# A gating stage with its small tensors in PSUM, and the elu parts moved between the first y blocks

## What was changed

- The vector length is made as one power of -1/2 on GpSimd from (variance x 128) / (variance + eps), and likewise the length of sim's columns, in place of a root on GpSimd and a guard and reciprocal on VectorE.
- The cosines, the largest logits (top8), the total, its inverse, sim_unit and the exponentials (gexp) lie in PSUM and not in SBUF.
- The four small operations of gate_logits become two over all tiles, and gate_argument stands ahead of find_idle.
- The low half of the linear weights (lin_low) is one operation on GpSimd, ahead of w3_low, and no longer three on VectorE.
- ScalarE casts xt_high(0), the linear weights, xt_high(1) and then w3; gate_exp stands after w3_high(1) and not after w3_high(3).
- ScalarE's four elu parts stand alternately with y_scale(0, 1), (0, 2), (0, 4) and (0, 5); VectorE's elu(0) follows y_add(0, 6), and elu(1) follows y_add(1, 0).
- TensorE has fewer warm-up products, and project(1) stands before y(0, 0).

```diff
...
         a_ps, b_ps, c_ps, d_ps = g_ps = [ctx.enter_context(nc.psum_tensor(f"g_ps{n}", [P, 512], F32))
                                          for n in range(4)]
+
+        small = [0, NT * E, NT * E + 8 * NT, NT * E + 9 * NT, NT * E + 10 * NT,
+                 (NT + 1) * E + 10 * NT]
+        cosines, top8, total, total_inv, sim_unit = (out_ps[:, a:b] for a, b in zip(small, small[1:]))
+        cosines, top8 = (t.rearrange("p (i n) -> p i n", i=NT) for t in (cosines, top8))
+        gexp = b_ps[:, 0:NT * E].rearrange("p (i n) -> p i n", i=NT)
+
         def banks(i):
             return y_ps if i == NT - 1 else (c_ps, d_ps, b_ps)
...
             g.memset(warm_bf[:, :], 1.0).then_inc(ones_set, 1)
             g.memset(ones[:, :], 1.0).then_inc(ones_set, 1)
-            g.memset(half[:, :], 0.5)
             g.memset(neg_half[:, :], -0.5).then_inc(halves_set, 1)
             g.memset(v_ones[:, :, :, :, :], 1.0).then_inc(v_set, 1)
...
                 pool.wait_ge(var_ready, n + 1)
                 g.tensor_tensor(rstd[:, tiles], var_eps[:, tiles], neg_half[:, tiles], ALU.pow).then_inc(rstd_ready, 1)
-            def sim_root():
-
-                pool.wait_ge(sim_norm_read, 1)
-                g.tensor_tensor(sim_n[:, 1:2], sim_n[:, 0:1], half[0:E, 0:1], ALU.pow).then_inc(sim_root_ready, 1)
-
-            def deviation_sum():
-
-                pool.wait_ge(var_sum_ready, 1)
-                g.tensor_tensor(dev_sum[:, :], var_sum[:, :], half[:, :], ALU.pow).then_inc(dev_sum_ready, 1)
+            def sim_inverse():
+
+                pool.wait_ge(sim_guarded, 1)
+                g.tensor_tensor(sim_n[:, 1:2], sim_n[:, 0:1], neg_half[0:E, 0:1], ALU.pow).then_inc(sim_inv_ready, 1)
+
+            def length_inverse():
+
+                pool.wait_ge(ratio_step, 2)
+                g.tensor_tensor(length_inv[:, :], ratio[:, 1, :], neg_half[:, :], ALU.pow).then_inc(length_ready, 1)
+
+            def lin_low():
+
+                pool.wait_ge(lin_hi_ready, 1)
+                g.tensor_tensor(lin_lo[:, :], lin_w, lin_hi[:, :], ALU.subtract).then_inc(lin_lo_ready, 1)
             def w3_low(n):
...
             inverse_deviation(0)
-            sim_root()
+            sim_inverse()
             inverse_deviation(1)
-            deviation_sum()
+            length_inverse()
+            lin_low()
             w3_low(0)
             w3_low(1)
...
             act.wait_ge(gate_loaded, 16)
             a_.activation(sig[:, 0, :], gates, ACT.Exp, scale=-1.0).then_inc(gates_exp, 1)
-            act.wait_ge(lin_loaded, 16)
-            a_.activation(lin_hi[:, :], lin_w, ACT.Copy).then_inc(lin_hi_ready, 1)
+
+            def lin_high():
+
+                act.wait_ge(lin_loaded, 16)
+                a_.activation(lin_hi[:, :], lin_w, ACT.Copy).then_inc(lin_hi_ready, 1)
             def cast_masks():
                 act.wait_ge(out_w_loaded, 16)
...
             def gate_exp():
                 act.wait_ge(gate_arg_ready, 1)
-                a_.activation(gexp[:, :, :], gate_sb[:, 0, :, :], ACT.Exp).then_inc(gate_exp_ready, 1)
+                a_.activation(gexp, gate_arg[:, :, :], ACT.Exp).then_inc(gate_exp_ready, 1)
             def elu_exp(n):
...
             xt_high(0)
+            lin_high()
+            xt_high(1)
             w3_high(0)
-            xt_high(1)
             w3_high(1)
+            gate_exp()
             w3_high(2)
             w3_high(3)
-            gate_exp()
+            y_scale(0, 1)
             elu_exp(0)
+            y_scale(0, 2)
             elu_relu(0)
+            y_scale(0, 4)
             elu_exp(1)
-            y_scale(0, 1)
-            y_scale(0, 2)
+            y_scale(0, 5)
             elu_relu(1)
-            y_scale(0, 4)
-            y_scale(0, 5)
             v_high()
             y_scale(0, 7)
...
                 dve.wait_ge(mv_ready, (n + 1) * NT // 2)
                 v.tensor_scalar(var_eps[:, tiles], mv[:, tiles, 1], LN_EPS, None, ALU.add).then_inc(var_ready, 1)
-            def sum_variance():
-                dve.wait_ge(mv_ready, NT)
-                v.tensor_scalar(var_sum[:, :], mv[:, :, 1], float(D), None, ALU.mult).then_inc(var_sum_ready, 1)
+            def variance_inverse():
+
+                dve.wait_ge(var_ready, 2)
+                v.reciprocal(var_inv[:, :], var_eps[:, :]).then_inc(var_ready, 1)
+
+            def length_squared():
+
+                dve.wait_ge(var_ready, 3)
+                v.scalar_tensor_tensor(out=ratio[:, 0, :], in0=mv[:, :, 1], scalar=float(D), in1=var_inv[:, :],
+                                       op0=ALU.mult, op1=ALU.mult).then_inc(ratio_step, 1)
+
+            def length_guard():
+                dve.wait_ge(ratio_step, 1)
+                v.tensor_scalar(ratio[:, 1, :], ratio[:, 0, :], NORM_EPS * NORM_EPS, None, ALU.max).then_inc(ratio_step, 1)
             def sim_square():
                 dve.wait_ge(gate_loaded, 16)
                 v.tensor_tensor(sim_sq[:, :], sim, sim, ALU.mult).then_inc(sim_sq_ready, 1)
-            def sim_norm():
+            def sim_guard():
                 dve.wait_ge(sim_norm_ready, 1)
-                v.tensor_copy(sim_n[:, 0:1], y_ps[2][0:E, 0:1]).then_inc(sim_norm_read, 1)
+                v.tensor_scalar(sim_n[:, 0:1], y_ps[2][0:E, 0:1], NORM_EPS * NORM_EPS, None, ALU.max)\
+                 .then_inc(sim_guarded, 1)
             def sigmoid_sum():
                 dve.wait_ge(gates_exp, 1)
...
                 dve.wait_ge(sig_step, 1)
                 v.reciprocal(sigmoid[:, :], sig[:, 1, :]).then_inc(sig_step, 1)
-            def sim_guard():
-
-                dve.wait_ge(sim_root_ready, 1)
-                v.tensor_scalar(sim_n[:, 2:3], sim_n[:, 1:2], NORM_EPS, None, ALU.max).then_inc(sim_step, 1)
-
-            def sim_inverse():
-                dve.wait_ge(sim_step, 1)
-                v.reciprocal(sim_n[:, 3:4], sim_n[:, 2:3]).then_inc(sim_step, 1)
-
             def sim_diagonal():
-                dve.wait_ge(sim_step, 2)
-                v.tensor_scalar(sim_diag[:, :], ident[0:E, 0:E], sim_n[:, 3:4], None, ALU.mult).then_inc(sim_diag_ready, 1)
+                dve.wait_ge(sim_inv_ready, 1)
+                v.tensor_scalar(sim_diag[:, :], ident[0:E, 0:E], sim_n[:, 1:2], None, ALU.mult).then_inc(sim_diag_ready, 1)
             def normalise(i):
                 dve.wait_ge(rstd_ready, i // (NT // 2) + 1)
...
             def sim_scale():
                 dve.wait_ge(sim_inverse_ready, 1)
-                v.tensor_tensor(sim_unit[:, :], sim, y_ps[2][:, 0:E], ALU.mult).then_inc(sim_step, 1)
+                v.tensor_tensor(sim_unit, sim, y_ps[2][:, 0:E], ALU.mult).then_inc(sim_step, 1)
             def sim_high():
-                dve.wait_ge(sim_step, 3)
-                v.tensor_copy(sim_hi[:, :], sim_unit[:, :]).then_inc(sim_hi_ready, 1)
+                dve.wait_ge(sim_step, 1)
+                v.tensor_copy(sim_hi[:, :], sim_unit).then_inc(sim_hi_ready, 1)
             def sim_low():
                 dve.wait_ge(sim_hi_ready, 1)
-                v.tensor_tensor(sim_lo[:, :], sim_unit[:, :], sim_hi[:, :], ALU.subtract).then_inc(sim_ready, 1)
+                v.tensor_tensor(sim_lo[:, :], sim_unit, sim_hi[:, :], ALU.subtract).then_inc(sim_ready, 1)
             def xt_low(n):
                 cols = slice(n * T // 2, (n + 1) * T // 2)
...
                 v.tensor_tensor(xt_lo[:, cols], g_ps[n][:, 0:T // 2], xt_hi[:, cols], ALU.subtract)\
                  .then_inc(xt_lo_ready, 1)
-            def length(n):
-
-                if n == 0:
-                    dve.wait_ge(rstd_ready, 2)
-                    dve.wait_ge(dev_sum_ready, 1)
-                    v.tensor_tensor(nrm[:, 0, :], dev_sum[:, :], rstd[:, :], ALU.mult).then_inc(nrm_step, 1)
-                elif n == 1:
-                    dve.wait_ge(nrm_step, 1)
-                    v.tensor_scalar(nrm[:, 1, :], nrm[:, 0, :], NORM_EPS, None, ALU.max).then_inc(nrm_step, 1)
-                else:
-                    dve.wait_ge(nrm_step, 2)
-                    v.reciprocal(nrm[:, 2, :], nrm[:, 1, :]).then_inc(nrm_step, 1)
-
-            def lin_low(n):
-                cols = slice(n * D, (n + 1) * D)
-                dve.wait_ge(lin_hi_ready, 1)
-                v.tensor_tensor(lin_lo[:, cols], lin_w[:, cols], lin_hi[:, cols], ALU.subtract)\
-                 .then_inc(lin_lo_ready, 1)
-
-
-            top_relu, busy, total, inv = top8[:, :, 0], *(gmax[:, k, :] for k in range(3))
-            weight = gate_sb[:, 1, :, :]
+            top_relu = top8[:, :, 0]
             mine = logits[:, :, 0:E]
+            def scale_cosines():
+
+                dve.wait_ge(logits_ready, 1)
+                dve.wait_ge(length_ready, 1)
+                v.tensor_tensor(cosines, y_ps[1][:, 0:NT * E].rearrange("p (i e) -> p i e", e=E),
+                                over_e(length_inv[:, :]), ALU.mult).then_inc(cosines_ready, 1)
+
             def gate_logits():
-                dve.wait_ge(logits_ready, 1)
-                dve.wait_ge(nrm_step, 3)
```

(90 more changed lines are left out.)

## What the kernel has to compute

```python
xn = layernorm(x)
# gating
logits = normalize(xn) @ normalize(sim, axis=0) - sigmoid(gates)      # 16 per token
gated = relu(logits); mask = gated > 0, or the two largest logits where nothing is above 0
rw = softmax(where(mask, gated, -inf))                                # 16 weights per token
# expert attention: q, k and v are mixed from 16 experts, width 64 each
q, k, v = (einsum('te,ted->td', rw, einsum('tc,ecd->ted', xn, w)) for w in (q_proj, k_proj, v_proj))
attn = causal_softmax(q @ k.T / 8) @ v
ffn = einsum('ted,edc->tc', attn[:, None, :] * rw[..., None], o_proj)
# linear attention, 16 heads of 8
q = elu(xn @ Wq + bq) + 1; k = elu(xn @ Wk + bk) + 1; v = xn @ Wv + bv
lin = (q @ running_sum(k v^T)) / (q @ running_sum(k) + 1e-6) @ Wo + bo
out = x + lin + ffn
```

## The kernel as it stood

| | before |
|---|---|
| time, median of 3 executions | 68.79 us (lowest 67.78) |
| span of the profiled execution (slowest core, 5) | 66.4 us |
| spans of the 8 cores in it | 64.0 to 66.4 us |
| PE busy | 56.6 us (85%) |
| DVE busy | 52.8 us (79%) |
| ACT busy | 38.3 us (58%) |
| POOL busy | 41.3 us (62%) |

### Its profile

The page is one execution under the profiler, slowest core; times in us unless marked ns, Lnnn a source line. Parts: engine busy times, 40 slices in busy tenths (PEclk is TensorE's granted clock), DMA queues, the critical chain, the costliest instruction groups (busy, mean ns, idle before and its releaser), DMA issues.

```text
span 66.4 us, 1604 instructions; the slowest of 8 cores (64.0 to 66.4 us)
## 1 busy us (share of the span) xinstructions
PE 56.6 (85%) x591; PEld 41.2 (62%) x591; DVE 52.8 (79%) x150; ACT 38.3 (58%) x93; POOL 41.3 (62%) x46
## 2 busy tenths in 40 slices
PE   4959999995059997995999999999968999999930
PEld 4947577362024573662956858667747689999920
DVE  2849659999889499999888999999839997818820
ACT  2410465829295779999972294898722795860000
POOL 6918919998014699879969967106696199093000
PEclk9999999999985699999999999999999999999999
DMA  0638999920000211000002699999500000000031
GB/s 0 188 76 193 279 276 326 398 82 0 0 0 11 33 27 17 0 0 0 6 19 64 74 122 212 238 228 222 112 10 0 0 10 0 0 0 0 10 118 39
DMA packets 4375, 5.63 MB, mean 85 GB/s; under 512 B 1408, under 2 KB 2560, under 8 KB 4368
## 3 DMA queue, kind: packets, MB, share of 16 engines
q1 hardware_dynamic: 4224, 5.43, 33.7%
q10 hardware_dynamic: 144, 0.10, 0.5%
HBM read 5.09 MB, written 0.29 MB: 81 GB/s over the span
## 4 chain that ended last, share of the span: by engine, by line
PE 27%; DMA 21%; DVE 14%; ACT 7%; issue 5%; SPq 4%; DVEq 0%
DMA rw_spread<-rw_rows 18%; PE out_ps L1357 6%; SPq L334 4%; PE g_ps L1343 3%; PE g_ps L1367 3%; PE y_ps L1118 2%; ACT y_tmp L564 2%; DMA rw_rows<-rw_t 2%; DVE top L806 2%; PE y_ps L1120 2%; PE y_ps L1119 2%; DVE acc_v L893 2%; DVE q_groups L850 2%; PE g_ps L1336 2%; ACT q_groups L518 2%
## 5 line engine op out<-in xcount | busy, mean ns | idle before, releaser
L388 POOL TENSOR_TENSOR acc_s<-acc_s,y_tmp 128x384 f32<-128x384 f32 x13 | 13.3, 1023 | 9.6 <-ACT y_tmp L564 9.2
L1118 PE MATMUL y_ps<-w_hi,xt_hi 128*128 128x384 f16 x32 | 11.2, 351 | 3.5 <-DVE acc_v L893 3.5
L564 ACT ACTIVATE y_tmp<-y_ps,rw 128x192 f32<-128x192 f32 x26 | 9.5, 420 | 4.6 <-PE y_ps L1120 4.5
L1120 PE MATMUL y_ps<-w_hi,xt_lo 128*128 128x384 f16 x32 | 11.2, 349 | 0.0
L1119 PE MATMUL y_ps<-w_lo,xt_hi 128*128 128x384 f16 x32 | 11.0, 345 | 0.0
L413 POOL TENSOR_TENSOR mixed_lo<-mixed,mixed_hi 128x512 f16<-128x512 f32 x6 | 6.9, 1160 | 3.8 <-ACT mixed_hi L586 3.8
L897 DVE SCALAR_TENSOR_TENSOR acc_v<-y_ps,rw,acc_v 128x192 f32<-128x192 f32 x22 | 8.0, 408 | 1.3 <-PE y_ps L1120 1.2
L1130 PE MATMUL y_ps<-warm_bf 128*32 128x128 bf16 x64 | 7.7, 307 | 0.9 <-POOL warm_bf L349 0.9
L1130 PEld LDWEIGHTS y_ps<-warm_bf 128*32 128x32 bf16 x64 | 6.3, 141 | 2.5 <-issue 1.6
L378 POOL TENSOR_TENSOR w_lo<-stage,w_hi 128x768 f16<-128x768 f32 x4 | 6.7, 1694 | 1.6 <-ACT w_hi L486 1.6
L1118 PEld LDWEIGHTS y_ps<-w_hi,xt_hi 128*128 128x128 f16 x32 | 3.3, 102 | 5.9 <-DVE acc_v L893 4.3
(11 more groups left out here) (183 smaller groups left out, 151.1 us busy)
## 6 DMA issues: line engine op xcount, KB each, us to landing
rw_spread<-rw_rows SPq DMA_DIRECT2D x4, 512.0 KB, 10.8
stage<-w_in SPq DMA_DIRECT2D x4, 384.0 KB, 8.1
out_pack<-out_pack_in SPq DMA_DIRECT2D x1, 776.0 KB, 10.4
x<-x_in SPq DMA_DIRECT2D x2, 128.0 KB, 3.6
lin_pack<-lin_pack_in SPq DMA_DIRECT2D x1, 256.0 KB, 5.8
out<-out_sb SPq DMA_DIRECT2D x1, 192.0 KB, 2.2
v_blocks<-v_ones SPq DMA_DIRECT2D x8, 18.0 KB, 1.9
gate_pack<-gate_pack_in ACTq DMA_DIRECT2D x1, 99.0 KB, 3.3
```

Source lines behind the costliest of these rows:

```text
L388: g.tensor_tensor(acc_s[:, i, :, :], acc_s[:, i, :, :], y_tmp[:, count % TMP, :, :], ALU.add)\
L564: a_.activation(dst, bank[:, u * W3:(u + 1) * W3], ACT.Copy, scale=rw[:, i, 2 * p + u:2 * p + u + 1]).then_inc(y_read["S"], 1)
L1118: t_.matmul(dst, lh, rh, start=True, stop=False)
L1120: last = t_.matmul(dst, ll, rh, start=False, stop=True)
```

## A guess before measuring

VectorE's chain to rw was taken to bound the first 19 us. Of 4.1 us gained there, some 1.3 us are lost to GpSimd's delay and the elu parts; about 2.8 us reach the end: 65.8 us, range 64.2 to 67.6 us.

## Timing with the edit

Run time went down by 1.2%.

| | before | after |
|---|---|---|
| device time, median of 20 executions each | 68.54 us | 68.41 us |
| ratio after / before, 95% interval | | 0.988 [0.984, 0.993] |
| span of the profiled execution, slowest core | 66.4 us | 65.8 us |
| PE busy | 56.6 us | 54.9 us |
| DVE busy | 52.8 us | 48.8 us |

The kernel is faster by 1.2%, about 0.8 us; the forecast was 2.8 us less.

The account below looks back on a forecast made before the run.

Parts of the forecast that it names:

- The direction: Whole kernel: faster by over 2% at chance 0.80, within 2% at 0.16, slower by over 2% at 0.04.
- The gain at rw: End of VectorE's chain to rw: rw ready at about 14.1 us in place of 18.17 us, 4.1 us earlier.
- three short steps of VectorE: Guard, low half and sum for top2, stretched to the ends of GpSimd's w_lo operations: give back 1.1, 1.6 and 1.4 us.
- the last part of the weights' low halves: GpSimd's last w_lo part: ends near 17.0 us in place of 16.42 us, and y(0, 6) can't start before it.
- the price of the elu part: ScalarE's elu parts between y blocks, second elu sum behind two more y_adds: with GpSimd's delay, costs some 1.3 us.
- The moment of the sum: VectorE's second elu sum, before at 21.18 us: put at about 21 us, with TensorE waiting for it in k_to_tokens.
- The spreading of rw: Transfers after the transposed rw is stored: their 12.12 us start about 2.8 us earlier, as does all other work in order.
- The way to the other side: elu(1) near 24 us behind y_add(0, 6), group_q and y_add(1, 0): k_to_tokens starts as now, 68.8 us, no change.

## Afterwards

### Why the prediction was wrong

- **The direction was right, the size was not.** Forecast were 65.8 us (64.2 to 67.6), 2.8 us less than before; measured were 68.41 us and a ratio of 0.988, about 0.8 us less. (The terms of the sum, taken from the 68.79 us then known, give 66.0 us and not 65.8 us; the difference is small beside the miss.)
- **The gain at rw was forecast as 4.1 us and was 5.2 us** (18.0 to 12.8 us, median of the cores). The mechanism was as forecast: three short steps of VectorE no longer stretch to the ends of GpSimd's operations. The step for the two largest logits, one of its inputs moved to PSUM, took 0.17 us in place of 1.60 us while GpSimd was busy as before. More came on top of the three: the low half of the second part of x, which needs a cast of ScalarE that now stands earlier in its list, began on VectorE at 8.73 us in place of 9.98 us (slowest cores). No run separates these parts.
- **GpSimd was forecast to end the last part of the weights' low halves near 17.0 us, 0.6 us later than before.** It ended at 15.94 us (9.50 + 6.44), 0.5 us earlier, so this term cost nothing.
- **The step that failed is the price of the elu part, forecast, together with GpSimd's delay, as 1.3 us; it was 3.4 us.** The main cause of the small result is that VectorE makes k's elu sum only behind y_add(0, 6), group_q and y_add(1, 0), and TensorE, which takes its list in order, waits for it 2.38 us with the transposes of k. About 0.8 us of that is the sum itself, which took 1.48 us on the slowest core, held up by GpSimd, and 0.69 us on the slowest core before. With both engines' elu orders put back the kernel took 64.33 us, 6.1% under before, where the change is 1.2% under it: the elu part costs 4.9%, 3.4 us. Put into the kernel before by itself it made that kernel 6.2% slower. The moment of the sum was forecast well (about 21 us; it began at 20.16 us on the slowest core and ended at 21.5 us in the median), but not what it means: it ended at 22.3 us before, so of a lead of 5.2 us at rw only 0.7 us was left at the sum, and 1.3 us where TensorE began the transposes (22.9 to 21.6 us). A sum that had carried the lead to that point would have shown it: a sum that begins at 21 us and takes 0.69 us lets the transposes begin at 21.7 us, and on the slowest core before they began at 23.69 us, so at most 2.0 us could be left, not 2.8 us.
- **Which half of it.** With VectorE's old order alone the kernel took 65.57 us (0.962 of before), with ScalarE's old order alone 69.51 us (1.018). So VectorE's new order costs in both cases, 2.6% with ScalarE's new order and 7.9% with the old one. ScalarE's new order gains 2.9% with VectorE's new order and costs 2.3% (0.962 - 0.939) once the sum stands early. Neither half alone has the whole 4.9%.
- **A second, smaller loss was not forecast.** The spreading of rw was taken to move forward with all else. Its last transfer was issued 2.2 us earlier but ended 0.66 us earlier, and VectorE waited 1.93 us for it. With these transfers fed from the input (so that the mixed products are made from other numbers) and issued near 21 us the kernel took 66.77 us, 0.972 of before against 0.988, some 1.1 us, with intervals that touch. It doesn't simply add to the 3.4 us: with both elu orders put back this wait was shorter too, 0.70 us on the slowest core. Why the transfer took 13.69 us in place of 12.12 us is open; in that edit its place in time and its source changed at once. The earlier issue isn't shown to be the reason: with ScalarE's old order alone a core that issued it at 35.63 us had 13.77 us.
- **The clock of TensorE was not in the sum.** After the 2.38 us of waiting four of the eight cores ran at 0.57 to 0.62 of the full clock from 22 to 26 us, and took about 1.05 us more than the other four from the transposes to the first mixed product. Their spans (63.6 to 65.8 us) don't stand out from the others (63.1 to 65.4 us), so nothing shows it as the main cause.
- **The way to the other side was named right**: k's elu sum comes late because it stands behind three pieces of work. It was priced as no change at 68.8 us with a sum near 24 us; in fact a sum at 21.5 us was late enough to take most of the gain.

### What to carry to other kernels

Carry a lead from milestone to milestone: a chain that ends 5 us earlier is worth at the end no more than what is left at the points where engines meet again. Here 5.2 us at rw were 1.3 us at the k transposes and 0.8 us in the time. When a stall at the head of a list goes away, look anew at the order of what was written behind it; here work that had been placed to fit an old stall was moved further back just when it became urgent. Small tensors put in PSUM free short VectorE steps from the long GpSimd operations beside them: the step for the two largest logits fell from 1.60 to 0.17 us.

### What the hardware showed that was not expected

- An elu sum, a scalar_tensor_tensor with two f32 inputs in SBUF, is caught by GpSimd as well. On the slowest core k_t took 0.69 us before, with GpSimd idle when it began, and 1.48 us in the change: it began at 20.16 us beside v_lo, which ended at 21.10 us, and ended 0.54 us after that. It isn't the change that brings this: before, k_t took 1.48 us on the cores 2, 3, 6 and 7, on core 2 beside GpSimd's sum of the scaled blocks. In the kernel without the elu part q_t took 1.73 us beside w_lo. The Trainium skill, "SBUF — State Buffer", section "SBUF: two separate sides", says that a VectorE operation with two SBUF inputs and a GpSimd operation that reads SBUF take one pair of ports as an exclusive lock, for the whole instruction. The traces agree: delayed elu sums end 0.54 to 0.55 us behind the other engine's operation whenever they began, and the step for the two largest logits, with one input in PSUM, shows no delay (0.17 us). Two inputs aren't needed: the guard of the vector length before, with one input in SBUF, took 1.10 us beside w_lo.
- A hole of 2.4 us in TensorE's work, after a stretch of broken work, was followed by 1.2 GHz on four of eight cores (0.57 to 0.62 of full clock on average from 22 to 26 us) and not on the other four, in the same execution. The price can be read from the cores side by side: 24.3 against 23.2 to 23.3 us from the k transposes to the first mixed product. With k_t earlier, in the kernel without the elu part, all eight had 1.00 there; with ScalarE's old order alone the hole was 3.4 us, and seven of eight had 0.50 to 0.70.
